# Softmax attention with row maxima on one core: side jobs of the next batch at other visits, GpSimd's and SyncE's programs reordered

### Which function is being tuned?

```python
for each batch of 8, T = 512, D = 128, H = 16 heads of 8:
x  = L0_attn_x                              # (8, 512, 128) f32
xn = _layernorm(x)

# attention
q, k, v = split_heads(xn @ Wq), split_heads(xn @ Wk), split_heads(xn @ Wv)
v_r    = jnp.einsum('bhnd,sd->bhns', v, rope)
scores = softmax(jnp.einsum('bhnd,bhmd->bhnm', q, k) / sqrt(8))
out    = jnp.einsum('bhnm,bhms->bhns', scores, v_r)
out    = jnp.einsum('bhnt,ts->bhns', out, rope)
attn   = out.transpose(0, 2, 1, 3).reshape(B, T, D) @ Wo + bo

# feed-forward, one group of weights per batch, no nonlinearity
h1  = jnp.einsum('gmh,goh->gmo', xg, W1) + b1[:, None, :]
ffn = jnp.einsum('gmo,gho->gmh', h1, W2) + b2[:, None, :]

result = x + attn + ffn
```

### Which lines change?

SIDE_OF gives for b % 3 at which visit of batch b each side job stands. For b % 3 = 0, k goes from 5 to 3, v from 9 to 5, out0 from 11 to 9 and out1 from 15 to 11; for b % 3 = 2 q goes from 2 to 0, k from 6 to 2, v from 10 to 6, out0 from 11 to 10 and out1 from 13 to 12. Batch 0 keeps its visits, since a line behind the table overrides them (k at 3, w12 at 5, v at 9, as before), and b % 3 = 1 stays as it was. GpSimd splits q before split_max(4b+1), multiplies the bias before split_max(4b+2) (not in batch 0), and normalises before split_max(4b+3). SyncE stores k right behind q, issues load_stack(0) before store_u(b, 0) and so before store_max(4b+2), and stores y before load_stack(2).

```diff
--- before.py
+++ after.py
@@ -85,13 +85,13 @@
 
 
 SIDE_OF = [
-    {1: ("q", 1), 5: ("k", 1), 9: ("v", 1), 13: ("w12", 1), 17: ("xnT", 2), 11: ("out0", -1), 15: ("out1", -1)},
+    {1: ("q", 1), 3: ("k", 1), 5: ("v", 1), 13: ("w12", 1), 17: ("xnT", 2), 9: ("out0", -1), 11: ("out1", -1)},
     {1: ("q", 1), 3: ("k", 1), 7: ("v", 1), 15: ("w12", 1), 19: ("xnT", 2), 11: ("out0", -1), 13: ("out1", -1)},
-    {2: ("q", 1), 6: ("k", 1), 10: ("v", 1), 14: ("w12", 1), 18: ("xnT", 2), 11: ("out0", -1), 13: ("out1", -1)},
+    {0: ("q", 1), 2: ("k", 1), 6: ("v", 1), 14: ("w12", 1), 18: ("xnT", 2), 10: ("out0", -1), 12: ("out1", -1)},
 ]
 SIDE_AT = {first_visit(b) + v: (name, b + of) for b in range(B) for v, (name, of) in SIDE_OF[b % 3].items()
            if 0 <= b + of < B}
-SIDE_AT |= {0: ("xnT", 1), 3: ("k", 1), 5: ("w12", 0)}
+SIDE_AT |= {0: ("xnT", 1), 5: ("w12", 0), 9: ("v", 1)}
 JOBS = [SIDE_AT[v] for v in sorted(SIDE_AT)]
 
 
@@ -755,28 +755,30 @@
             inverse_std(1)
             normalise(1)
             for b in range(B):
+                if b < B - 1:
+                    split_qk(b + 1, 0)
                 split_max(4 * b + 1)
                 if b < B - 1:
-                    split_qk(b + 1, 0)
                     split_qk(b + 1, 1)
-                split_max(4 * b + 2)
                 if b == 0:
                     pool.wait_ge(side_evac, job("w12", 0) + 1)
                     add_bias(0)
-                if b < B - 1:
-                    pool.wait_ge(side_mm, job("w12", b) + 1)
+                if 0 < b < B - 1:
                     multiply_b1(b + 1)
+                split_max(4 * b + 2)
                 if b > 0:
                     norm(b - 1)
-                split_max(4 * b + 3)
+                if b == 0:
+                    pool.wait_ge(side_mm, job("w12", 0) + 1)
+                    multiply_b1(1)
                 if b + 2 < B:
                     inverse_std(b + 2)
                     normalise(b + 2)
+                split_max(4 * b + 3)
                 if b < B - 1:
+                    split_max(4 * b + 4)
                     pool.wait_ge(side_evac, job("w12", b + 1) + 1)
                     add_bias(b + 1)
-                if b < B - 1:
-                    split_max(4 * b + 4)
 
         @block.sync
         def _(sp):
@@ -850,14 +852,15 @@
                 sp.dma_start(out[b, :, :].rearrange("(c p) d -> p c d", p=P), y[:, :, :]).then_inc(y_out, 16)
 
             def batch(b):
+
                 last = b == B - 1
                 if b > 0:
                     tiles_done(4 * b - 1)
                     load_stack(3)
-                    if not last:
-                        sp.wait_ge(side_mm, job("w12", b) + 1)
-                        load_ffn(b + 1)
                     store_u(b - 1, 3)
+                if 0 < b < B - 1:
+                    sp.wait_ge(side_mm, job("w12", b) + 1)
+                    load_ffn(b + 1)
                 store_max(4 * b + 1)
                 if b > 0:
                     load_heads(b - 1)
@@ -866,19 +869,19 @@
                         sp.wait_ge(stack_in[g], 64 * b + (64 if g else 0))
                     sp.wait_ge(qk_split, 4 * b + 2)
                     store_q(0)
+                    sp.wait_ge(qk_split, 4 * b + 4)
+                    store_k(0)
                 if b > 0:
                     store_rden(b - 1)
                 if not last:
-                    sp.wait_ge(qk_split, 4 * b + 4)
-                    store_k(0)
+                    tiles_done(4 * b)
+                    stored(b + 1)
+                    load_stack(0)
                     store_u(b, 0)
                 if b > 0:
                     load_rden(b - 1)
                 store_max(4 * b + 2)
                 if not last:
-                    tiles_done(4 * b)
-                    stored(b + 1)
-                    load_stack(0)
                     if b == 0:
                         sp.wait_ge(side_mm, job("w12", 0) + 1)
                         load_ffn(1)
@@ -886,13 +889,12 @@
                     load_stack(1)
                     store_u(b, 1)
                 store_max(4 * b + 3)
+                if b > 0:
+                    store_y(b - 1)
                 if not last:
                     tiles_done(4 * b + 2)
                     load_stack(2)
                     store_u(b, 2)
-                if b > 0:
-                    store_y(b - 1)
-                if not last:
                     store_max(4 * b + 4)
 
             x_rows = x.rearrange("b (c p) d -> p (b c) d", p=P)
```

### Where does the old version spend its time?

One profiled execution on the slowest core, in us unless ns is written; L12 is line 12 of the kernel. 1 busy time (PEld: TensorE's weight loads), 2 busy tenths in 40 slices (PEclk: granted clock), 3 DMA queues, 4 the chain that ended last, 5 costly groups with the idle time before them and its releaser, 6 DMA issues.

```text
span 424.9 us, 7280 instructions
## 1 busy us (share of the span) xinstructions
PE 399.9 (94%) x2534; PEld 185.9 (44%) x2534; DVE 343.9 (81%) x623; ACT 318.9 (75%) x627; POOL 124.3 (29%) x189
## 2 busy tenths in 40 slices
PE   8889989999999899999999999998899989999996
PEld 5454435434453344434443355333454434443433
DVE  2998986979898877999788998898579978899612
ACT  7307876888788766988777887887579877788883
POOL 5172325043411425025420435025140351000100
PEclk9999998999999989999999999999899999999999
DMA  6563551237223461346323461334413451221000
GB/s 167 176 203 117 190 157 53 64 100 254 70 83 109 154 208 25 96 142 216 96 81 109 154 216 51 102 112 172 129 51 109 162 184 58 84 56 59 3 27 25
DMA packets 40712, 49.13 MB, mean 116 GB/s; under 512 B 6650, under 2 KB 23323, under 8 KB 40672
## 3 DMA queue, kind: packets, MB, share of 16 engines
q1 hardware_dynamic: 40676, 48.67, 37.2%
HBM read 27.48 MB, written 20.68 MB: 113 GB/s over the span
## 4 chain that ended last, share of the span: by engine, by line
PE 76%; DMA 9%; ACT 6%; SPq 3%; POOL 2%; DVE 2%; issue 1%; DVEq 0%; POOLq 0%
PE ps_u L310 27%; PE ps_e L286 23%; PE ps_m L275 11%; DMA q_stack<-max_rows 5%; ACT probs L486 4%; PE ps_side L238 3%; PE ps_side L245 2%; PE ps_side L252 2%; PE ps_e L294 2%; PE ps_side L256 1%; SPq L819 1%; DMA k_scratch<-parts 1%; PE ps_side L241 1%; DMA w2T<-in_w2t 1%; DMA k_stack<-k_scratch 1%
## 5 line engine op out<-in xcount | busy, mean ns | idle before, releaser
L560 DVE TENSOR_REDUCE negmax<-ps_m 128x1 f32<-128x512 f32 x512 | 320.1, 683 | 52.2 <-PE ps_m L275 49.4
L486 ACT ACTIVATE probs<-ps_e 128x512 f32<-128x512 f32 x512 | 268.9, 602 | 56.3 <-PE ps_e L286 56.0
L275 PE MATMUL ps_m<-k_stack,q_stack 62*128 62x512 f32 x512 | 184.8, 454 | 2.6 <-DVE k_stack L567 1.3
L286 PE MATMUL ps_e<-q_stack,k_stack 64*128 64x512 f32 x512 | 171.9, 437 | 8.9 <-DMA q_stack<-max_rows 7.9
L310 PE MATMUL ps_u<-probs,v_ones 128*32 128x512 f32 x1024 | 137.2, 608 | 0.2 <-ACT u_sb L449 0.2
L286 PEld LDWEIGHTS ps_e<-q_stack,k_stack 64*128 64x128 f32 x512 | 83.5, 187 | 120.6 <-ACT probs L486 84.3
L275 PEld LDWEIGHTS ps_m<-k_stack,q_stack 62*128 62x128 f32 x512 | 83.1, 186 | 18.1 <-DVE negmax L560 9.1
L688 POOL TENSOR_TENSOR max_parts<-negmax,ones 128x16 fp32r<-128x16 f32 x32 | 7.1, 221 | 165.5 <-DVE negmax L560 165.3
L310 PEld LDWEIGHTS ps_u<-probs,v_ones 128*32 128x32 f32 x1024 | 20.2, 108 | 38.5 <-issue 35.0
L678 POOL TENSOR_TENSOR parts<-qk_f,ones 128x512 fp32r<-128x512 f32 x14 | 14.6, 1040 | 37.6 <-ACT qk_f L449 37.6
L724 POOL TENSOR_SCALAR xn<-x_all,mv,rstd 128x128 f32<-128x128 f32 x28 | 21.9, 794 | 0.7
(11 more groups left out here) (79 smaller groups left out, 218.5 us busy)
## 6 DMA issues: line engine op xcount, KB each, us to landing
q_stack<-q_scratch SPq DMA_DIRECT2D x62, 128.0 KB, 2.5
k_stack<-k_scratch SPq DMA_DIRECT2D x62, 128.0 KB, 2.7
q_scratch<-parts SPq DMA_DIRECT2D x14, 512.0 KB, 3.8
k_scratch<-parts SPq DMA_DIRECT2D x14, 512.0 KB, 3.5
w_sb<-in_w SPq DMA_DIRECT2D x8, 256.0 KB, 3.3
w2T<-in_w2t SPq DMA_DIRECT2D x8, 256.0 KB, 3.6
u_scratch<-u_sb SPq DMA_DIRECT2D x112, 18.0 KB
heads<-u_scratch SPq DMA_DIRECT2D x7, 256.0 KB, 3.4
```

Source lines behind the costliest of these rows:

```text
L275: nc.tensor.matmul(ps_m[:, m % ROUND, :], rows(q_stack, group, i, M_ROWS)[:, c * P:(c + 1) * P], rows(k_stack, group, i, M_ROWS), start=Tr ...
L286: nc.tensor.matmul(ps_e[:, slot % ROUND, :], rows(k_stack, group, i, E_ROWS)[:, c * P:(c + 1) * P], rows(q_stack, group, i, E_ROWS), start ...
L486: nc.scalar.activation(probs[:, n // GH % 3, n % GH, :], ps_e[:, E_SLOTS[n] % ROUND, :], ACT.Exp, scale=float(HD) ** -0.5).then_inc(e_done, 1)
L560: nc.vector.tensor_reduce(negmax[:, group % 2, column:column + 1], ps_m[:, m % ROUND, :], AX_X, ALU.max, negate=True).then_inc(m_done, 1)
```

### How long did it take before?

| | |
|---|---|
| median of 3 executions | 428.01 us (425.16 to 428.45) |
| profiled execution: its time, its span | 426.76 us, 424.9 us |
| PE, DVE, ACT, POOL busy | 399.9 (94%), 343.9 (81%), 318.9 (75%), 124.3 us (29%) |
| chain that ended last | PE 76%, DMA 9%, ACT 6%, SPq 3%, POOL 2%, DVE 2% |
| normalise: rstd (L715), four xn (L724) | 1.05 us; mean 794 ns of one |
| split_qk: first and second operation | 1040 and 1280 ns (means) |
| q_stack<-max_rows DMA (store_max), in the chain | 1.90 to 2.44 us |

### What did the forecast say?

TensorE, busy 94% of the span, was taken as the bound. Added waits of 18 us less a 7.5 us gain gave +10.5 us; with 1.5 us for the clock, 428 + 12 = 440 us, 8 in 10 between 431 and 448 us.

### What happened to the run time?

Run time went up by 8.9%.

The changed kernel takes 464.51 us (median of 4, 463.16 to 467.35) against 427.32 us before: 1.089 times as long, interval 1.082 to 1.095, or 37 us more. The forecast was 440 us. The direction was right; of the 37 us, 12 were forecast. A run more than 1.5% above the fastest of its kernel counts as slow and is left out of every ratio, while the medians in us take in all runs.

The account below looks back on a forecast made before the run.

Parts of the forecast that it names:

- That TensorE sets the pace and its idle time is seldom won back: Whole span: TensorE, busy 94% of it, sets the pace; the change is worth what it does to TensorE's waits.
- New waits of the transpose for GpSimd, since q is split ahead of the maxima, 10.5 us: Every batch splitting q: about 1.9 us in batches 0, 1, 3, 4, 6 (9.5 us), 0.5 us in 2 and 5.
- Normalise ahead of the maxima in batch 0, 2.5 us: GpSimd, batch 0: normalise(2), some 4.5 us, now stands before the already late split_max(3), costing 2.5 us more.
- The gain from the earlier k, 7.5 us: Batches 2 and 5: k's split no longer precedes split_max(4b+2), gaining about 3 us and 4.5 us.
- the output job at place 9 waiting for norm, 2 us: TensorE, batches 3 and 6: the output job at place 9 waits for norm, 1 us each.
- The stack load on SyncE, 3 us: SyncE, batches 0, 1 and 4: four stack loads, behind k's landing, precede store_max(4b+2), about 1 us each.
- The clock, 1.5 us: TensorE: waits near 2 us were followed by a lower clock, so 1.5 us was added.

### Why was the prediction right in direction and wrong in size?

The main cause of the 37 us is program order, above all SyncE's: with the load of the next batch's first stack put back behind the store of the maxima, the kernel took 438.1 us instead of 464.5, 26.4 us less. Putting the split of the maxima back ahead of q's on GpSimd gave 11.3 us alone (453.2 us), both together 35.9 us (428.6 us), and putting GpSimd's normalise of inputs back behind the split of the maxima gave another 6.5 us (422.1 us). These three places cost 42.4 us; the new visits of the side jobs, alone on the kernel before, gain 5.6 us (422.25 against 427.8 us). So the idea that the side jobs were moved to bad visits is refuted, and the other moves (the bias multiplied earlier, k and y stored earlier) came together to nothing that can be measured: the kernel that has them and the new visits took 422.1 us, the new visits alone 422.25 us.

- **That TensorE sets the pace and its idle time is seldom won back: right.** Its waits by cause rose by 26.3 us and its idle time by 25.3 us, and its matmuls took 12.6 us longer.
- **New waits of the transpose for GpSimd, since q is split ahead of the maxima, 10.5 us: right.** About 1.9 us was forecast in the five batches where q is projected at place 1 (the visit's number in its batch), 0.5 us in the two where it is at place 0. The waits were 1.81 to 1.89 us in the five (batches 0, 1, 3, 4 and 6) and 0.85 and 0.87 us in the two, and with the maxima's split put back ahead 11.3 us came back. The step that holds here is to lay the old trace's ready times (maxima at 86.33, q at 88.78, transpose at 89.84 us) against the new program order.
- **Normalise ahead of the maxima in batch 0, 2.5 us: too low.** The wait of TensorE there was 4.8 us, against 2.7 us before, but with the two other losses removed it was 7.6 us, and putting normalise back gave 6.5 us.
- **The gain from the earlier k, 7.5 us, and the output job at place 9 waiting for norm, 2 us: both a little low.** With the new visits alone batches 2 and 5 became 3.8 and 5.3 us shorter, 9.1 us, and batches 3 and 6, where the output job is at place 9, 2.3 and 1.7 us longer, 4.0 us. The two terms together, a gain of 5.5 us, match the 5.6 us measured.
- **The stack load on SyncE, 3 us: the failed step.** It was put at 1 us in each of three batches, less than the 1.9 us that issuing the four loads took in batch 3; put back behind the store of the maxima it gave 26.4 us. Two things were missing. First, the landing of k was named, but no time was left for waiting for it. In batch 3 SyncE went on only 4.9 us after the last store of k was issued, having stood still for 3.8 us; in batches 0 to 6 such waits were 20.4 us in 7 in the changed kernel and 0.4 us in 1 before. Second, the stack load was charged to the maxima alone. But the store of the heads and the load of the sums' reciprocals stand behind it too, and the reciprocals release norm (GpSimd's division of the heads by the sums) and norm the output job, which the new visits had moved two visits forward in batches 3 and 6. TensorE's waits for norm went from none that the trace lists to 11.4 us, 6.2 us in batch 3 alone, and those for the stored maxima from 7.9 to 13.0 us. With only the heads and reciprocals put back ahead of the stack load, the kernel took 444.3 us: 20.2 of the 26.4 us, norm's waits down to 4.1 us and the maxima's to 5.9 us, and SyncE no longer waited for k in any batch.
- **The clock, 1.5 us: mis-sized.** The same 2534 matmuls took 12.6 us longer (399.9 to 412.5 us). After the waits of 1.82 us in batch 0 and 1.88 us in batch 1 the granted clock was 0.50 for some microseconds (1.2 instead of 2.4 GHz), though not after the 1.81 us in batch 3; the projection of k behind the 1.88 us wait of batch 1 took 2.08 us instead of 1.12. Half speed was granted for some 49 us instead of 10 us. Behind the 6.2 us wait for norm in batch 3 it was 0.50 too (221 to 225 us). The prediction saw slow matmuls behind old waits and added 1.5 us for all of the new ones. This term and the stack load's overlap: the slow matmuls behind the waits for norm and for the stored maxima are part of the 26.4 us. With the stack load put back, TensorE was busy 7.2 us less (405.3 us); with the maxima's split put back alone, no less (412.7 us).

The Trainium skill says in "DMA: Bandwidth & Descriptors", section "Anatomy of one DMA — SWDGE (gpsimd) path", which is written of DMAs that GpSimd issues, that DMA engines do not wait on semaphores and that the wait is the issuing sequencer's, before dispatch. The trace of the changed kernel, whose DMAs SyncE issues, agrees: from 210.95 to 214.76 us the queue issued nothing, though the heads were ready at 212.27.

The Trainium skill says in "TensorE: Matmul & The Clock Gate", section "Part 1: The HAM clock gate", that the clock has two levels, 1.2 and 2.4 GHz, and is set by how busy TensorE has been of late. This trace agrees in that a short stretch behind a wait shows either 0.50 or 1.00, and that the fall came behind waits (2.18 us busy of 4, then 0.50 from 42 to 45 us); but with 2.19 us busy of 4 in batch 3 the clock stayed at 1.00, so these busy times of a stretch just before don't foretell it.

What stays open: how the 26.4 us divide between the late norm and the late maxima. With the heads and the reciprocals alone ahead, 6.2 us of it by the medians stayed (some 3 us by the two shorter of its four runs); the rest can't be parted, since moving the heads and the reciprocals ahead also let the maxima leave sooner. Whether the clock would have stayed up with the same idle time spread out was not tried.

### What carries over to other kernels?

When an engine or a DMA queue runs one program in order, "in the order in which the inputs come" isn't enough: put first what the bounding engine will wait for soonest, and before moving a wait forward list all that then stands behind it, each followed to its last reader. A wait for a DMA's landing was the dearest thing to move forward here (26.4 us); short issues placed ahead of it run while the data is still landing, as the 20.2 us won by putting five issues a batch ahead of it show. And cost each new idle stretch of TensorE with the slow matmuls behind it: here 25.3 us more idle time came with 12.6 us of slower matmuls.

### What was not expected of the hardware?

- A wait of 1.82 us, in a stretch of 4 us with 2.18 us of work, was followed by a granted clock of 0.50 from 42 to 45 us; TensorE was busy all of those 3 us. A wait of 1.81 us in batch 3, in 4 us with 2.19 us of work, was not followed by a drop, so the length of the wait and the busy time around it did not decide it.
- The stores of k to DRAM took up to 5.4 us from issue to landing in the changed kernel (least 3.2, median 4.5 us over 16 issues), and in the kernel before 2.7 to 5.5 us (median 3.6), so that a wait for them placed right behind their issue can cost several microseconds.
